# Three more matmuls on constants in each chunk of a state-space stage

### What does this kernel compute?

```python
z = u @ W_in                      # x (256), B and C (16 heads x 64 each), dt (16)
x = silu(causal_conv(z[..., :D_INNER]))
delta = softplus(dt + delta_param)
a_bar = exp(-delta * abs(dt))
def step(h, inp):
    a_t, x_t, b_t, c_t = inp
    h = a_t[:, :, None, None] * h + x_t[..., None] * b_t[:, :, None, :]
    return h, einsum('bhds,bhs->bhd', h, c_t)
gate = sigmoid(u @ W_gate)
y = gate * y
y = y * rsqrt(mean(y * y, axis=-1, keepdims=True) + RMS_EPS) * norm_w
return y @ W_out
```

### What was edited?

Two matmuls of 512 columns, on constants alone, are put at the start of TensorE's program in the first block, ahead of its wait for `hc`. They write `p_x`, which the transposes at the end of the block write anew. One more is put at the start of TensorE's program in the second block, ahead of `p_col`; it writes `p_st`, which is written anew later. No result is used.

```diff
                 @block.tensor
                 def _(pe):
+
+                    for k in range(2):
+                        nc.tensor.matmul(p_x[:], c.mean, c.square, start=True, stop=True)
                     pe.wait_ge(hc_ready, 1)
                     nc.tensor.matmul(p_g[:, 0:HEADS], hc[:], w_dt, start=True, stop=True).then_inc(proj, 1)
                     nc.tensor.matmul(p_g[:, 256:512], hc[:], w_gate, start=True, stop=True).then_inc(proj, 1)
...
+                    nc.tensor.matmul(p_st[:], c.mean, c.square, start=True, stop=True)
                     nc.tensor.matmul(p_col[:, 0:HEADS], c.upto, la[:], start=True, stop=True).then_inc(scol_done, 1)
                     for q in range(4):
```

### What did one profiled run look like?

How to read it: one execution, slowest core, us unless ns; L and a number is a source line. 1 busy time by engine, 2 the same in 40 slices (tenths; PEclk the granted TensorE clock), 3 DMA queues, 4 the chain that set the end, 5 groups by cost and what they waited for, 6 DMA issues and landing times. The chain is left out here.

```text
span 10167.7 us, 147883 instructions
## 1 busy us (share of the span) xinstructions
PE 8432.2 (83%) x27422; PEld 4572.5 (45%) x27422; DVE 7895.3 (78%) x50402; ACT 5774.6 (57%) x36310; POOL 0.2 (0%) x4
## 2 busy tenths in 40 slices
PE   6879567643888888888888888888888888888887
PEld 5763433321444444444444444444444444444442
DVE  4543354456888888888888888888888888888884
ACT  2213133321666666666666766666666666666661
POOL 0000000000000000000000000000000000000000
PEclk7779688876999999999999999999999999999998
DMA  0000000000000000000000000000000000000000
GB/s 25 0 17 0 6 6 6 9 2 11 21 26 18 18 18 18 26 18 18 18 26 18 18 18 18 26 18 18 18 18 26 18 18 18 18 26 18 18 9 11
DMA packets 22048, 164.94 MB, mean 16 GB/s; under 512 B 5742, under 2 KB 10134, under 8 KB 12246
## 3 DMA queue, kind: packets, MB, share of 16 engines
q1 hardware_dynamic: 17803, 152.03, 3.8%
q10 hardware_dynamic: 3403, 4.59, 0.1%
HBM read 154.50 MB, written 2.11 MB: 15 GB/s over the span
## 5 line engine op out<-in xcount | busy, mean ns | idle before, releaser
L1718 PE MATMUL scan_carr<-top_constants 128*128 128x512 f32 x12288 | 5780.0, 606 | 0.0
L1718 PEld LDWEIGHTS scan_carr<-top_constants 128*128 128x128 f32 x12288 | 2179.2, 191 | 1959.7 <-issue 1959.7
L1714 PE MATMUL scan_carr<-scan_hist,top_constants 128*128 128x32 f32 x4096 | 836.8, 287 | 793.3 <-DVE scan_hist L1858 793.3
L1711 PEld LDWEIGHTS scan_carr<-top_constants 128*128 128x128 f32 x4096 | 778.4, 190 | 1049.3 <-issue 1049.3
L1714 PEld LDWEIGHTS scan_carr<-scan_hist,top_constants 128*128 128x128 f32 x4096 | 609.2, 188 | 1020.4 <-DVE scan_hist L1858 1020.4
L1759 ACT ACTIVATE scan_in_act<-scan_to_act 128x16 f32<-128x16 f32 x2048 | 344.1, 168 | 992.0 <-DVE scan_to_act L1827 992.0
L1858 DVE SCALAR_TENSOR_TENSOR scan_hist<-scan_rec,scan_ug 128x32 f32<-128x32 f32 x2048 | 393.6, 192 | 454.3 <-ACT scan_rec L1771 368.9
L1746 ACT ACTIVATE scan_to_dve<-scan_to_act 128x16 f32<-128x16 f32 x2048 | 344.1, 168 | 680.3 <-DVE scan_to_act L1812 680.3
L1711 PE MATMUL scan_carr<-top_constants 128*128 128x32 f32 x4096 | 623.6, 234 | 69.7 <-PEq L54 69.7
L1812 DVE TENSOR_TENSOR_SCAN scan_to_act<-scan_power 128x48 f32<-128x48 f32 x2048 | 546.0, 267 | 104.2
L1825 DVE TENSOR_TENSOR scan_pairs<-scan_to_dve,scan_units 128x32 f32<-128x32 f32 x4096 | 578.7, 183 | 0.0
(11 more groups left out here) (635 smaller groups left out, 13982.4 us busy)
## 6 DMA issues: line engine op xcount, KB each, us to landing
scan_rows<-recurrence_rows SPq DMA_DIRECT2D x64, 2048.0 KB, 7.0
l2a_packed<-in_L_attn SPq DMA_DIRECT2D x8, 774.5 KB, 4.3
top_constants<-in_constants SPq DMA_DIRECT2D x1, 2239.0 KB, 11.1
l0f_w<-in_L_ffn_W SPq DMA_DIRECT2D x1, 2048.0 KB
l0f_w<-in_L_ffn_W ACTq DMA_DIRECT2D x1, 2048.0 KB
mod_w<-in_L_wmod SPq DMA_DIRECT2D x4, 384.0 KB, 4.7
l0a_w_in<-in_L_attn_W_in SPq DMA_DIRECT2D x1, 1160.0 KB, 5.4
top_x<-in_x ACTq DMA_DIRECT2D x1, 1024.0 KB, 10.1
```

The lines of the kernel that those rows point to most:

```text
L1711: nc.tensor.matmul(carr[s % 2][:, 0:32], c.mean, c.eps32, start=True, stop=False)
L1714: nc.tensor.matmul(carr[s % 2][:, 0:32], c.mean, hist[b][:, r].rearrange("p c n -> p (c n)"), start=False, stop=True).then_inc(carrier, 1)
L1718: nc.tensor.matmul(carr[(s + 1) % 2][:], c.mean, c.square, start=True, stop=True)
```

### How long did it take before?

| what | value |
|---|---|
| median of 3 runs | 10175.07 us (10163.58 to 10180.05) |
| profiled execution, own time | 10169.66 us |
| its span in the profile | 10167.7 us |
| granted TensorE clock, mean over the span | 0.936 |
| granted clock, mean over the state-space stage (92.3 to 671.3 us) | 0.75 |
| TensorE busy in that stage | 482.3 of 579.0 us |
| VectorE, ScalarE busy in that stage | 316.2 and 116.3 us |
| first projection of the first and of the last chunk | 92.32 and 635.05 us |

### What happened to the run time?

New time over old: 1.0058, so slower.

The kernel with the three matmuls takes 10231.84 us (median of 5 runs, 10226.61 to 10237.12), the one before 10173.27 us beside it. The ratio is 1.0058, with a 95% interval of 1.0043 to 1.0073: 58.6 us or 0.6% slower. The profiled execution took 10237.12 us, the longest of the five, with a span of 10235.2 us.

A forecast was written before the change was run, and what follows sets the result against it. TensorE was taken to bound most of each state-space chunk, its clock deciding the rest. Per chunk 3.4 - 1.7 + 0.9 = 2.6 us, 42 us in 16, plus 5 us for shifted falls, gave 10222 us, range 10145 to 10268 us.

The forecast's parts named there:

- That TensorE bounds the stage, and that the pair is not hidden: State-space stage: TensorE busy 482 of 579 us; of the first pair's 3.7 us about 3.4 delay the first projection.
- That 1.7 us a chunk come back: Chunk start: constants take the slow 3.4 us, so the projections run at 2.4 GHz, returning 1.7 us a chunk.
- That the third matmul costs 0.94 us: Second block's entry: the third matmul stands behind TensorE's 1.14 us wait, so its 0.94 us are added in full.
- That the later falls shift, with 5 us allowed for it: Later work in the stage meets the clock's falls at other places; 5 us more allowed, with a wide margin both ways.
- The forecast sum of 2.6 us a chunk: Each state-space chunk: 3.4 - 1.7 + 0.9 = 2.6 us more, 42 us in 16 chunks.
- The strongest way to a faster kernel: Added columns hold 2.4 GHz; all sixteen chunks near 33.9 us plus at most 0.9, about 10153 us; faster: chance 0.22.

### Why was the prediction right in its size, and which step was not?

**The main cause of the outcome: columns in series.** The kernel became 58.6 us slower because the added matmuls stand in TensorE's chain in all sixteen chunks and nothing hides them. A chunk runs from its copy of `hc` on VectorE, its start, to the next one, and "at equal clock" compares chunks of two kernels that spend the same time at 2.4 GHz. Among chunks that spend 20.5 us there, one takes 33.9 us before and 38.7 us after, 4.7 us more, or 76 us in sixteen. Measured one by one in the same manner, the pair ahead of the first projection alone costs 3.1 us and the matmul ahead of the sum of decays alone 1.6 us; they add up to 4.7. Against this stands a little clock: a chunk is at 2.4 GHz for 18.6 us in the mean instead of 17.9, which at the 0.9 us of chunk length that each such microsecond is worth gives 0.6 x 0.9 x 16 = 9 us back. The sum is 67 us; the traces show the stage 65.3 us longer (576.7 to 642.0), in an execution that was the slowest of five.

**That TensorE bounds the stage, and that the pair is not hidden: right.** It was said that the pair delays the first projection by about 3.4 us, as TensorE enters the block together with VectorE, whose copy takes 0.23 us. In the changed kernel's timeline the first projection starts 3.23 us after that copy begins, and 0.28 before:

```profile
415.69 3.42 PE L400 MATMUL ssm_ps_x<-top_constants 128*128 128x512 f32 x4 [3.59 <-PEq L54]
415.72 0.23 DVE L440 COPY ssm_hc<-top_h 128x128 f32 x1 [3.11 <-PEq L54]
...
418.95 0.29 PE L402 MATMUL ssm_ps_g<-l0a_w_in,ssm_hc 128*128 128x16 f32 x2
```

The delay is 2.95 us in this chunk and 3.3 us where the clock rises later. The 3.4 us of the prediction were a little high for that; four times its own 0.94 us less 0.23 is 3.5. The Trainium skill, "TensorE: Matmul & The Clock Gate", What's actually happening, says that the throttled clock is the default and activity releases it. The trace agrees: the pair runs at 1.2 GHz after 3.59 us of idle time, and the clock rises at its end, at 418.6 us.

**That 1.7 us a chunk come back: wrong.** This is the step that failed. It was taken that the constants use up the slow start, that the projections then run at 2.4 GHz, and that this is gained. The first half happens in eight chunks; in the other eight the first 0.7 to 2.2 us of projections are slow still. Nor was 3.4 us the usual slow start of the kernel before: it was that of one chunk, and over the sixteen it went from 3.2 to 6.4 us. The gain does not stay, because the clock does not fall at the same work as before: a stretch of 20.5 us at 2.4 GHz that starts earlier in the work also ends earlier in it. With the pair alone such stretches end 6.5 to 8.1 us behind the start of the `p_sc` matmuls that follow TensorE's 0.50 us wait in the second block; in the kernel before they end 8.4 to 8.8 us behind it. The price agrees: with the pair alone, chunks with 20.5 us at 2.4 GHz take 37.0 us, and with the pair replaced by an idle TensorE and 3.3 us of VectorE work, chunks with 20.5 us take 37.05, against 33.9 before. At equal clock the pair pays back nothing: it costs 3.1 us, not 1.7.

**That the third matmul costs 0.94 us: too small.** It took 0.93 us from its start to that of the next matmul, but at equal clock the chunk with it alone is 1.6 us longer. That fits a stretch at 2.4 GHz that does not grow with the added work: what stood in its last microsecond now runs at 1.2 GHz. This part was not measured by itself.

**That the later falls shift, with 5 us allowed for it: they did shift, but to the other side.** The forecast sum of 2.6 us a chunk (42 us) and 5 us of allowance came to 47 us; measured were 4.1 us a chunk in the trace and 58.6 us in the median. The sum lacked 2.1 us a chunk at equal clock (34 us: 1.4 a chunk for the pair, 0.7 for the third matmul), and the shifted falls gave 9 us back where 5 us of loss had been allowed. That 47 lies near 58.6 is in part luck: two errors of opposite sign.

**The strongest way to a faster kernel: half of it is real.** It held that the added columns keep the clock up through the chunks that lose it early. With the pair alone just this happens: all sixteen chunks have 20.5 us at 2.4 GHz, where before only eight had, and 37 us of the pair's 49 come back in the trace. That kernel is only 13.4 us slower than the one before (ratio 1.0015, 1.0005 to 1.0024). But the columns' own 3.1 us a chunk were set at nothing in that rival, and the chunks come to 37.0, not to 34.8 us. With the third matmul added, nine of the sixteen lose the clock early again.

**Why nine chunks lose it early.** In the changed kernel the clock falls 20 to 21 us after the start of these chunks, 2.2 to 2.9 us behind the end of a wait of 0.50 us for VectorE, while matmuls of 16 columns alternate with those of 128; in the seven others it falls at 25 to 26 us. The rows of such a fall:

```profile
434.00:435.00 1.00, 1.00 (x10) 0.88 (x9) 1.00 (x4) 0.43 (x1) 0.00 (x0) 1.00 0.00 0
435.00:436.00 1.00, 1.00 (x9) 1.00 (x9) 0.82 (x2) 0.20 (x1) 0.00 (x0) 0.85 0.00 0
436.00:437.00 1.00, 1.00 (x7) 1.00 (x5) 0.00 (x0) 0.00 (x0) 0.00 (x0) 0.50 0.00 0
```

TensorE is counted busy in all three, and the clock goes from 1.00 to 0.50. With a matmul of 512 columns put into that wait, all such falls are gone, also in the six chunks whose clock rises as early as in the nine: the time at 2.4 GHz rises from 18.6 to 21.1 us a chunk, and the stage falls from 642.0 to 614.8 us, with more work in it. The kernel's ratio is 1.0039 instead of 1.0058; the intervals (1.0025 to 1.0053, 1.0043 to 1.0073) overlap, so the gain of the whole kernel is not certain. So a fall at this place hangs on what TensorE does there. The other traces bear the part of waits out. In the six kernels that keep the wait, all 31 falls of this kind lie 2.0 to 2.9 us behind its end; in all traces the 14 falls that come after only 6.8 us at 2.4 GHz lie 2.1 to 2.2 us behind the end of another wait, the 1.14 us at the entry into the second block. Many chunks pass both waits without a fall. Only the late falls, 23 us and more after the start among matmuls of 16 and 32 columns, have no wait over 0.2 us in the 6 us before them. The Trainium skill, "TensorE: Matmul & The Clock Gate", A second HAM failure mode: psum-queue depth-cycling, tells of a clock that swings because of short idle times between groups of matmuls. The traces agree for the wait of 0.50 us, in so far as filling it took the falls away; the fill also replaced idle time with wide matmuls, so idle time and width are not told apart.

**What stays open.** Which of two neighbouring chunks gets the long stretch depends on where the rise comes in it. In the changed kernel a rise 2.9 to 4.3 us after the start went with 17.1 us, one at 4.6 to 5.8 us with 20.5. Why a stretch ends at one narrow place and passes another was not settled. So the time at 2.4 GHz of a new variant could not be forecast here: for four of six variants the total, or the time of the stage, missed what was expected on this account, each time with the price at equal clock in or near an expected size. No run filled the wait with narrow matmuls, which would tell width from idle time.

### What carries over to other kernels?

Where TensorE's clock swings within a loop, compare iterations that spend equal time at the high clock: the price of a change shows there and adds up (3.1 + 1.6 = 4.7 us), while totals do not (13.4 and 20.1 us one by one, 58.6 together). Filler matmuls ahead of the work were not paid back by the faster clock that they handed on, for the fast stretch then ended earlier in the work; they gave something back only where they made the stretches longer. Look for the rows in which the clock falls and see what stands just before them; filling an idle 0.50 us there cost 0.5 us a chunk at equal clock and, with the other three matmuls in place, gave back more in the trace.

### What did the runs show of the hardware that was not expected?

- In the changed kernel the granted clock fell while TensorE was counted busy in every microsecond around the fall, the longest idle time in the 6 us before it being 0.50 us. The Trainium skill, "TensorE: Matmul & The Clock Gate", Why this matters for your kernels, names long idle gaps between bursts as what to avoid; here a wait of 0.50 us, or matmuls of 16 and 32 columns with no such wait near them, went with the same loss.
- A small thing at the start of a chunk can cost much: two matmuls of 128 columns, 0.5 us a chunk at equal clock (9 us in all), made the kernel 0.83% slower (0.66% to 1.00%), because the mean time at 2.4 GHz went from 17.9 to 12.0 us a chunk. Two of 512 columns in the same place raised it to 20.5.
- The pattern can settle into one kind of chunk. With the one matmul in mid-block alone, the rise came 6.2 to 6.4 us after the start in the last fourteen chunks, which took 37.6 us each.
